# Attention scores in fp32 on 32-row groups of the array, with keys and queries masked per head on GpSimd, packed loads and experts taken two sequences at a time

## The chip, the cores and the metric

The program runs on the eight cores of one Trainium2 chip, each core on its own share of the batch, with no traffic between them. The metric is the device time of the slowest core in microseconds (us); the kernel before takes 191.56 us, the median of three runs (188.76, 191.56 and 192.54).

## What is computed

Two layers over 32 sequences of 128 tokens and 128 features, with a second set of sequences as context. Each core has four sequences. The reference, cut to what matters:

```python
# layer 0: cross attention, 16 heads of 8 features, rotary positions on queries and keys, softmax over 128 keys
x = x + _L0_xattn_ref(_layernorm(x), ctx, ctx, Wq, Wk, Wv, Wo)
# layer 0: mixture of 8 experts of width 256, top 2, all experts computed for all tokens
comb = sum(one_hot(idx) * w)                      # w: the two largest gates, normalised
h = relu(einsum('nd,edh->enh', x, W1) + b1); y = einsum('enh,ehd->end', h, W2) + b2
x = x + einsum('end,ne->nd', y, comb)
# layer 1: the same attention with biases, and key k visible to query q where q-64 <= k <= q
x = x + _L1_xattn_ref(_layernorm(x), ctx, ctx, ...)
# layer 1: feed-forward 128 -> 512 -> 128 with ternary weights, activations rounded to 8 bits per token, gelu between
x = x + _L1_ffn_ref(_layernorm(x), W1, b1, W2, b2)
```

## The kernel before

A **unit** u is one sequence in one layer: units 0 to 3 are the four sequences of layer 0, units 4 to 7 those of layer 1. Every engine has its own program, a list of calls written out by hand, and runs it strictly in that order; semaphores join the lists. The lists interleave the attention of one unit with the experts of others. SyncE issues all loads at the start, in the order in which they are needed, and the four stores at the end.

Attention of a unit goes as follows. `normalise` makes the layer norm on VectorE (the reciprocal deviation comes from GpSimd, `norm_eps` and `inverse_std`), `turn_xn` turns it on TensorE, and `project_kv` and `project_q` give queries, keys and values with tokens on partitions. VectorE rotates them (`rotate`, `rotated`, L1002 to L1014). So that bf16 matmuls give scores of fp32 precision, each query and key is then written as three bf16 parts in six rows of 8 (`high_parts`, `middle_again` on ScalarE; `rest`, `middle_parts`, `low_parts` on VectorE), which fills a slot of 64 contraction rows per head. `turn_qk` (L584) turns the 16 slots, two heads at a time, and ScalarE copies them to `QKT` (L851).

The scores are made twice. `scores(u, q)` (L600) makes four heads with queries on partitions, and `maxima` (L1045) takes each query's maximum over the keys. `scores_turned(u, q)` makes the same four heads with keys on partitions: for each head one bf16 matmul over 64 rows (L624), then one over all 128 rows that adds the negated maxima, kept in two bf16 parts (L626); in layer 1 the latter carries the mask too. ScalarE takes the exponential (`exps`, L865), `weighted` (L639) multiplies by the values with four heads side by side in 32 columns each, a column of ones giving the denominators, and `turn_o`, `divide`, `turn_on`, `project_out` and `residual` finish the unit. In layer 1 `scores` starts with a matmul of 512 columns that adds the mask (L596).

The experts run in three groups of sequences, `GROUPS = ((0, 1), (1, 2), (3, 1))` (first sequence, count). For each expert `moe_hidden` (L705) makes two hidden blocks in fp32, `moe_relu` (L898) moves them, `moe_out` (L723) makes the output, and `moe_add` (L1134) adds it, weighted, to X. `L705` and `L723` use all 128 rows. The feed-forward of a sequence (`ffn_...`) starts when its unit of layer 1 is done. Where TensorE would stand idle, at the start and at the end, the list has `keep_warm` (L532), matmuls whose result nobody reads.

An fp32 matmul stands in the trace as two matmul instructions, an fp32 transpose and a bf16 matmul as one.

Of the kernel before, what the change touches and what calls it, by code (L numbers as in the profile page):

```python
# [5 lines left out]
F32 = mybir.dt.float32  # L6
# [11 lines left out]
H = 16  # L18
# [4 lines left out]

GROUPS = ((0, 1), (1, 2), (3, 1))
NG, G = len(GROUPS), max(n for _, n in GROUPS)
GROUP_OF = [g for g, (_, n) in enumerate(GROUPS) for _ in range(n)]


GATES_TURN = 2
ADDS = E + 2  # L30
# [8 lines left out]

SLOT = 64
ROWS = 6 * DH
SPARE = SLOT - ROWS
SLOT_KEYS = S - SPARE
Q_HIGH, K_HIGH = slice(2, 5), slice(0, 3)
BOTH_HIGH, BOTH_MID = 2, 5
Q_MID, K_MID = 1, 3
Q_LOW, K_LOW = 0, 4


UNITS = 2 * B


TURNS = [
    ("qk", 0, 0), ("qk", 0, 1), ("qk", 1, 0), ("max", 0, 0), ("qk", 1, 1), ("max", 0, 1), ("qk", 2, 0),
    ("max", 1, 0), ("qk", 2, 1), ("max", 1, 1), ("max", 2, 0), ("qk", 3, 0), ("max", 2, 1), ("qk", 3, 1),
    ("max", 3, 0), ("max", 3, 1), ("qk", 4, 0), ("qk", 4, 1), ("max", 4, 0), ("max", 4, 1), ("qk", 5, 0),
    ("qk", 5, 1), ("max", 5, 0), ("qk", 6, 0), ("max", 5, 1), ("qk", 6, 1), ("max", 6, 0), ("max", 6, 1),
    ("qk", 7, 0), ("qk", 7, 1), ("max", 7, 0), ("max", 7, 1),  # L60
]

MAX_ASIDE = (0,1,6,7)
QUARTERS = 4
SCORE_BANKS = 2


SCORES = [
    ("max", 0, 0), ("max", 0, 1), ("max", 0, 2), ("max", 0, 3), ("turned", 0, 0), ("turned", 0, 1),
    ("max", 1, 0), ("max", 1, 1), ("turned", 0, 2), ("turned", 0, 3), ("max", 1, 2), ("max", 1, 3),  # L70
    ("max", 2, 0), ("max", 2, 1), ("turned", 1, 0), ("turned", 1, 1), ("max", 2, 2), ("turned", 1, 2),
    ("turned", 1, 3), ("max", 2, 3), ("turned", 2, 0), ("turned", 2, 1), ("max", 3, 0), ("max", 3, 1),
    ("turned", 2, 2), ("turned", 2, 3), ("max", 3, 2), ("max", 3, 3), ("turned", 3, 0), ("turned", 3, 1),
    ("turned", 3, 2), ("turned", 3, 3), ("max", 4, 0), ("max", 4, 1), ("max", 4, 2), ("max", 4, 3),
    ("turned", 4, 0), ("turned", 4, 1), ("turned", 4, 2), ("turned", 4, 3), ("max", 5, 0), ("max", 5, 1),
    ("max", 5, 2), ("max", 5, 3), ("turned", 5, 0), ("turned", 5, 1), ("max", 6, 0), ("max", 6, 1),
    ("turned", 5, 2), ("turned", 5, 3), ("max", 6, 2), ("max", 6, 3), ("turned", 6, 0), ("turned", 6, 1),
    ("turned", 6, 2), ("turned", 6, 3), ("max", 7, 0), ("max", 7, 1), ("max", 7, 2), ("max", 7, 3),
    ("turned", 7, 0), ("turned", 7, 1), ("turned", 7, 2), ("turned", 7, 3),
]  # L80
BIAS_ROWS = 3


def build(nc, t, out):
    ctx = ExitStack()
    with ctx:
# [10 lines left out]
        X = sb("X", [128, B, D])  # L97
        ctxT = sb("ctxT", [128, B, S])
        ident = sb("ident", [128, 128])
        identb = sb("identb", [128, 128], BF16)  # L100
        rope = sb("rope", [128, 2, 2, 2, DH])
        pick = [sb(f"pick_max{i}", [128, H, 128], BF16) for i in range(2)]
        mask = sb("mask", [128, 128], BF16)
        spare_rows = sb("spare_rows", [128, 2, SPARE], BF16)
        iota = sb("iota", [128, E])
        wqkv = [sb(f"wqkv{i}", [128, 3 * D]) for i in range(2)]
        wo = sb("wo", [128, 2, D])
        bo = sb("bo", [128, D])
# [4 lines left out]
        ones3 = sb("ones3", [3, 128], BF16)  # L113
        wg = sb("wg", [128, E])
        bg = sb("bg", [E, 1])
        w1 = sb("w1", [128, E, HID])
        b1 = sb("b1", [128, E, NCH])
        w2 = sb("w2", [128, E, NCH, D])
        b2 = sb("b2", [E, D])
        fw1 = sb("fw1", [128, F])  # L120
        fw2 = sb("fw2", [128, FC, D])
# [24 lines left out]
        rot1 = [sb(f"rot1_{i}", [128, 2 * H, DH]) for i in range(2)]  # L146
        rot2 = [sb(f"rot2_{i}", [128, 2 * H, DH]) for i in range(2)]
        qk = [sb(f"qk{i}", [128, 2 * H, DH]) for i in range(2)]
        qk_rest = [sb(f"qk_rest{i}", [128, 2 * H, DH]) for i in range(2)]
        stack = [[sb(f"stack{L}{i}", [128, 2 * H + 1, SLOT], BF16) for i in range(2)] for L in range(2)]  # L150
        QKT = [[sb(f"QKT{i}{half}", [128, 2, H // 4, 128], BF16) for half in range(2)] for i in range(2)]
        V = [sb(f"V{i}", [128, H, 32]) for i in range(4)]
        nmax = [sb(f"nmax{i}", [128, H]) for i in range(2)]
        msplit = [sb(f"msplit{i}", [128, 128], BF16) for i in range(2)]
        mT = sb("mT", [128, 2, 2, 128], BF16)
        PT = [[sb(f"PT{i}{q}", [128, 4, 128]) for q in range(QUARTERS)] for i in range(2)]
        oT = [sb(f"oT{i}", [128, 4, 128]) for i in range(2)]
        rden = [sb(f"rden{i}", [128, H]) for i in range(2)]
# [4 lines left out]
        xg = [sb(f"xg{i}", [128, G, D]) for i in range(NG)]  # L163
        xgT = [sb(f"xgT{i}", [128, G, 128]) for i in range(NG)]
        lT = [sb(f"lT{i}", [E, G, 128]) for i in range(NG)]
        logit = sb("logit", [128, G, E])
        top = sb("top", [128, G, 8])
        topi = sb("topi", [128, G, 8], U32)
        topf = sb("topf", [128, G, 8])
        carry = sb("carry", [128, 2])  # L170
        gap = sb("gap", [128, G])
        egap = sb("egap", [128, G])
        egap1 = sb("egap1", [128, G])
        w_first = sb("w_first", [128, G])
        w_second = sb("w_second", [128, G])
        pick1 = sb("pick1", [128, G, E])
        pick2 = sb("pick2", [128, G, E])
        comb = [sb(f"comb{i}", [128, G, E]) for i in range(NG)]
        gatesT = sb("gatesT", [E, G, 128])
        hid = [sb(f"hid{i}", [128, NCH, G, 128]) for i in range(2)]  # L180


        fxn = [sb(f"fxn{i}", [128, D]) for i in range(B)]
        fxr = [sb(f"fxr{i}", [128, D]) for i in range(2)]
        fxq = [sb(f"fxq{i}", [128, D], BF16) for i in range(2)]
        fxqT = [sb(f"fxqT{i}", [128, 128], BF16) for i in range(2)]
# [4 lines left out]
        hpre = [sb(f"hpre{i}", [128, F]) for i in range(B)]  # L191
# [5 lines left out]
        yout = [sb(f"yout{i}", [128, D]) for i in range(B)]  # L197


        P_ps = ps("P_ps", [128, 512])  # L200
        T_ps = ps("T_ps", [128, 512])
        T_bf = T_ps[:, :].bitcast(BF16)
        S_ps = [ps(f"S_ps{i}", [128, 4, 128]) for i in range(SCORE_BANKS)]
        O_ps = ps("O_ps", [128, 512])
        H_ps = ps("H_ps", [128, 512])
        H_bf = H_ps[:, :].bitcast(BF16)
        H2_ps = ps("H2_ps", [128, 512])
        H2_bf = H2_ps[:, :].bitcast(BF16)
        Y_ps = ps("Y_ps", [128, 512])
        Y_bf = Y_ps[:, :].bitcast(BF16)  # L210


        loaded_x = [sem(f"loaded_x{s}") for s in range(B)]
        loaded_ident = sem("loaded_ident")
        loaded_proj = sem("loaded_proj")
        loaded_rope = sem("loaded_rope")
        loaded_ctx = sem("loaded_ctx")
        loaded_fbias = sem("loaded_fbias")
        loaded_obias = sem("loaded_obias")
        loaded_identb = sem("loaded_identb")  # L220
        loaded_pick = sem("loaded_pick")
        loaded_wo = sem("loaded_wo")
        loaded_bias = sem("loaded_bias")
        loaded_gate = sem("loaded_gate")
        loaded_w1 = sem("loaded_w1")
        loaded_w2 = sem("loaded_w2")
        loaded_ffn = sem("loaded_ffn")
        loaded_layer1 = sem("loaded_layer1")
        loaded_spare = sem("loaded_spare")

        PROJ_LOADS = PICK_LOADS = FFN_LOADS = FBIAS_LOADS = W2_LOADS = 16 * 2
        LAYER1_LOADS, GATE_LOADS = 16 * 3, 16 * 4
        out_done = sem("out_done")


        consts_pool = sem("consts_pool")

        V_SET, STACK_SET, SPLIT_SET, ALL_SET = 4, 6, 8, 10
        consts_small = sem("consts_small")
        warm_ready = sem("warm_ready")  # L240
        bias_step = sem("bias_step")
        bias3_ready = sem("bias3_ready")
        wabs_ready = sem("wabs_ready")
# [1099 lines left out]
```

## Time and profile before

| | before |
|---|---|
| time, median of 3 runs | 191.56 us (188.76 to 192.54) |
| span of the profiled execution, slowest core | 189.5 us |
| spans of all eight cores | 171.1 to 189.5 us |
| TensorE busy | 178.1 us, 94% of the span, 1235 matmul instructions |
| VectorE, ScalarE, GpSimd busy | 92.3, 88.3, 32.1 us |
| loads | 5.4 MB read, done 24 us after the start |
| chain of work that ended last | 86% of it on TensorE |

The profile is that of the slowest core. TensorE's granted clock is given as a share of 2.4 GHz: 1.00 is 2.4 GHz and 0.50 is 1.2 GHz. A matmul's row in the timeline lasts until its result has left the array, and the next one starts before that; so the spacing of starts tells what a matmul costs, and the rows of the chain of work count in that way.

### The profile page before, as it was taken

How to read it: one execution, taken by the hardware profiler on the slowest of the kernel's cores; microseconds unless marked ns; L12 is line 12 of the kernel's file. 1: busy time of each engine (PE TensorE's matmuls, PEld its weight loads, DVE VectorE, ACT ScalarE, POOL GpSimd, SP SyncE). 2: the span in 40 equal slices, each digit the busy share in tenths (PEclk: the TensorE clock that was granted, in tenths of full speed). 3: DMA queues.
4: the chain of work that ended last, by engine and by line, in shares of the span. 5: the costliest groups of instructions: out<-in, count | busy, mean ns of one | idle time of the engine just before them, and what ended most of it. 6: DMA issues, size and time to landing. Idle time of an engine off the chain costs nothing.

```text
span 189.5 us, 3564 instructions; the slowest of 8 cores (171.1 to 189.5 us)
## 1 busy us (share of the span) xinstructions
PE 178.1 (94%) x1235; PEld 112.3 (59%) x1235; DVE 92.3 (49%) x335; ACT 88.3 (47%) x197; POOL 32.1 (17%) x74
## 2 busy tenths in 40 slices
PE   7479999999999999999999999999999999999663
PEld 2236656555465787688776777865545655545231
DVE  1377853530244065267466445694435114706982
ACT  3056655443433446357453446674323542148462
POOL 8171300009600041010000040004000002002200
PEclk9975965555555599999999969998555555855999
DMA  4899800000000000000000000000000000000000
GB/s 80 203 260 318 280 12 0 0 3 2 0 3 0 0 0 3 0 0 5 0 0 0 3 3 0 0 5 0 0 3 0 0 3 0 0 0 5 2 28 28
DMA packets 4666, 5.93 MB, mean 31 GB/s; under 512 B 1437, under 2 KB 3752, under 8 KB 4392
## 3 DMA queue, kind: packets, MB, share of 16 engines
q1 hardware_dynamic: 4648, 5.70, 10.8%
q8 instruction: 10, 0.16, 0.3%
q14 instruction: 8, 0.07, 0.2%
HBM read 5.44 MB, written 0.26 MB: 30 GB/s over the span
## 4 chain that ended last, share of the span: by engine, by line
PE 86%; DVE 4%; DMA 3%; ACT 2%; issue 1%; POOL 1%; SPq 1%; POOLq 0%; DVEq 0%
PE S_ps L626 13%; PE S_ps L624 13%; PE H_ps L705 9%; PE Y_ps L723 9%; PE O_ps L639 7%; PE S_ps L600 7%; PE T_ps L584 6%; PE S_ps L596 3%; PE P_ps L558 3%; PE O_ps L648 3%; DMA X<-in_x 3%; PE O_ps L660 2%; PE P_ps L567 2%; SPq L386 1%; PE O_ps L653 1%
## 5 line engine op out<-in xcount | busy, mean ns | idle before, releaser
L626 PE MATMUL S_ps<-mT,pick_max 128*128 128x128 bf16 x128 | 33.7, 263 | 0.0
L624 PE MATMUL S_ps<-QKT 64*128 64x128 bf16 x128 | 33.2, 260 | 0.0
L865 ACT ACTIVATE PT<-S_ps 128x512 f32<-128x512 f32 x32 | 19.1, 596 | 28.2 <-PE S_ps L626 28.2
L1045 DVE TENSOR_REDUCE nmax<-S_ps 128x4 f32<-128x512 f32 x32 | 21.6, 690 | 20.6 <-PE S_ps L600 20.1
L898 ACT ACTIVATE hid<-H_ps,b 128x128 f32<-128x128 f32 (+1 forms) x48 | 18.1, 402 | 17.7 <-PE H_ps L705 17.0
L705 PE MATMUL H_ps<-xgT,w 128*128 128x128 f32 (+1 forms) x96 | 21.8, 344 | 0.0
L443 POOL TENSOR_SCALAR var_eps<-moments 128x1 f32<-128x1 f32 x16 | 3.8, 240 | 105.8 <-DVE moments L972 105.5
L624 PEld LDWEIGHTS S_ps<-QKT 64*128 64x128 bf16 x128 | 12.5, 98 | 14.8 <-issue 3.5
L723 PE MATMUL Y_ps<-w,hid 128*128 128x128 f32 x128 | 20.3, 291 | 0.0
L626 PEld LDWEIGHTS S_ps<-mT,pick_max 128*128 128x128 bf16 x128 | 12.9, 101 | 12.1
L1134 DVE SCALAR_TENSOR_TENSOR X<-Y_ps,comb,X 128x128 f32<-128x128 f32 x32 | 10.5, 348 | 19.5 <-PE Y_ps L723 19.3
L851 ACT COPY QKT<-T_ps 128x1024 bf16<-128x1024 bf16 x16 | 16.2, 1010 | 5.9 <-PE T_ps L584 5.8
L723 PEld LDWEIGHTS Y_ps<-w,hid 128*128 128x128 f32 x128 | 17.5, 201 | 1.6 <-issue 0.7
L705 PEld LDWEIGHTS H_ps<-xgT,w 128*128 128x128 f32 x96 | 16.1, 214 | 1.6 <-issue 1.0
L639 PE MATMUL O_ps<-PT,V 128*32 128x128 f32 x256 | 15.1, 388 | 0.0
L600 PE MATMUL S_ps<-QKT 64*128 64x128 bf16 x128 | 14.7, 265 | 0.0
L584 PE MATMUL T_ps<-identb,stack 128*128 128x128 bf16 x128 | 13.8, 272 | 0.0
L600 PEld LDWEIGHTS S_ps<-QKT 64*128 64x128 bf16 x128 | 8.3, 112 | 8.7 <-issue 7.8
L584 PEld LDWEIGHTS T_ps<-identb,stack 128*128 128x128 bf16 x128 | 11.2, 126 | 2.4 <-issue 1.3
L639 PEld LDWEIGHTS O_ps<-PT,V 128*32 128x32 f32 x256 | 9.3, 150 | 2.7 <-issue 1.9
L558 PE MATMUL P_ps<-wqkv,ctxT 128*128 128x256 f32 x16 | 7.4, 550 | 3.0 <-ACT V L828 2.8
L451 POOL TENSOR_TENSOR rstd<-var_eps,minus_half 128x1 f32<-128x1 f32 x16 | 9.1, 569 | 1.0
(135 smaller groups left out, 229.0 us busy)
## 6 DMA issues: line engine op xcount, KB each, us to landing
w<-in_w SPq DMA_DIRECT2D x2, 1024.0 KB, 8.2
pick_max<-in_c_pick SPq DMA_DIRECT2D x2, 512.0 KB, 8.4
fw<-in_fw SPq DMA_DIRECT2D x2, 256.0 KB, 5.9
wqkv<-in_wqkv SPq DMA_DIRECT2D x2, 192.0 KB, 6.3
X<-in_x SPq DMA_DIRECT2D x4, 64.0 KB, 4.7
fb<-in_fb SPq DMA_DIRECT2D x1, 256.0 KB, 9.0
out_x<-yout SPq DMA_DIRECT2D x4, 64.0 KB, 1.6
ctxT<-in_ctxT SPq DMA_DIRECT2D x1, 192.0 KB, 5.3
```

The lines of the kernel that those rows point to most:

```text
L558: pe.matmul(P_ps[:, 256:512], ctxT[:, s, :], wqkv[L][:, D:3 * D], start=(L == 0), stop=True, skip_group_check=True)
L584: mm = pe.transpose(T_bf[:, (which * (H // 4) + i) * 128:(which * (H // 4) + i + 1) * 128], stack[L][u % 2][:, h:h + 2, :].rearrange("p a ...
L600: mm = pe.matmul(bank[:, i, :], operands[r:r + SLOT, 0, i, :], operands[r:r + SLOT, 1, i, :], start=(L == 0), stop=True, skip_group_check= ...
L624: pe.matmul(bank[:, i, :], operands[r:r + SLOT, 1, i, :], operands[r:r + SLOT, 0, i, :], start=True, stop=False, skip_group_check=True)
L626: mm = pe.matmul(bank[:, i, :], pick[L][:, 2 * j + b, :], mT[:, u % 2, half, :], start=False, stop=True, skip_group_check=True)
L639: mm = pe.matmul(O_ps[32 * c:32 * c + 32, 128 * j:128 * j + 128], V[u % 4][:, h, :], PT[u % 2][2 * half + h % 2][:, (h % 8) // 2, :], star ...
L705: pe.matmul((H_ps, H2_ps)[c][:, 0:n * 128], w1[:, e, c * 128:(c + 1) * 128], xgT[g][:, 0:n, :], start=True, stop=True).then_inc(m_h_ps, 1)
L723: mm = pe.matmul(y, hid[e % 2][:, c, b, :], w2[:, e, c, :], start=(c == 0), stop=(c == NCH - 1), skip_group_check=True)
L851: act.copy(QKT[u % 2][half][:, :, :, :], T_bf.rearrange("p (a j q) -> p a j q", a=2, j=H // 4)).then_inc(qkT_sb, 1)
L865: act.activation(PT[u % 2][q][:, :, :], score_bank("turned", u, q)[:, :, :], ACT.Exp).then_inc(exp_ready, 1)
L898: act.activation(hid[e % 2][:, c, 0:n, :], (H_ps, H2_ps)[c][:, 0:n * 128].rearrange("p (b q) -> p b q", b=n), ACT.Relu, bias=b1[:, e, c:c ...
L1045: dve.tensor_reduce(nmax[u % 2][:, 8 * half:8 * half + 8].rearrange("p (i b) -> p b i", b=2)[:, b, :], score_bank("max", u, q)[:, :, :], A ...
```

## The change

Five parts, made together.

1. **Scores in fp32.** The three-part split, `turn_qk` and the copies of it are gone. Queries and keys are projected so that features lie on partitions (`project_q`, `project_k`, each with a second projection whose columns are swapped within pairs; one multiply and one add on VectorE then rotate them). Heads are 8 partitions, four heads a group of 32. GpSimd makes `K4` and `Q4`, four copies of keys or queries side by side, each with all but one of every four heads set to zero (`mask_keys`, `mask_queries`; 128x512 fp32). `scores(u, p)` is then two fp32 matmuls of 512 columns, each over the 32 rows of one group, into two banks. `scores_turned(u, p)` is the same with Q4, followed by eight bf16 matmuls of 128 columns over 32 rows that add the maxima.
2. **The mask of layer 1** is added by matmuls over all 128 rows, two of 512 columns ahead of every `scores` and of every `scores_turned`. The biases of layer 1 and of the experts come as matmuls over three bf16 rows.
3. **Maxima and exponentials** take 1024 columns at once (two banks), so half as many instructions.
4. **Experts** run in two groups of two sequences, with four buffers for the hidden blocks and any free bank (`BANKS`, a table written by hand).
5. **Loads** are packed: eleven large ones and a few small ones in place of about 30, 4.96 MB in all; the tables `pick` (two of 512 KB) are spread on chip. `keep_warm` is left only at the start.

The core of the diff:

```diff
-GROUPS = ((0, 1), (1, 2), (3, 1))
+GROUPS = ((0, 2), (2, 2))
+            def mask_keys(u):
...
+                pool.tensor_tensor(K4[u][:, :, :], K[L][:, s, :].unsqueeze(1).broadcast_to([128, PER_ROW, 128]),
+                                   hmask.unsqueeze(2).broadcast_to([128, PER_ROW, 128]), ALU.mult
+                                   ).then_inc(k4_ready, 1)
...
+            def scores(u, p):
...
+                if L == 1:
...
+                    for i in range(2):
+                        pe.matmul(both[:, i, :], identb, maskb[:, 0, :].unsqueeze(1).broadcast_to([128, 4, 128]),
+                                  start=True, stop=False, skip_group_check=True)
+                for i in range(2):
+                    at = row_group(2 * p + i)
+                    mm = pe.matmul(both[:, i, :], Q[u][at, :], K4[u][at, :, :], start=(L == 0), stop=True,
+                                   skip_group_check=True)
+                mm.then_inc(s_ps, 1)
...
+                for i in range(2):
+                    at = row_group(2 * p + i)
+                    pe.matmul(both[:, i, :], K[L][at, s, :], Q4[u % 4][at, :, :], start=(L == 0), stop=False,
                               skip_group_check=True)
...
-                for i in range(4):
-                    j = 4 * half + i
-                    pe.matmul(bank[:, i, :], operands[r:r + SLOT, 1, i, :], operands[r:r + SLOT, 0, i, :],
-                              start=True, stop=False, skip_group_check=True)
-                    mm = pe.matmul(bank[:, i, :], pick[L][:, 2 * j + b, :], mT[:, u % 2, half, :],
-                                   start=False, stop=True, skip_group_check=True)
...
+                for j in range(PER_ROW):
+                    for i in range(2):
+                        at = row_group(2 * p + i)
+                        mm = pe.matmul(both[:, i, j * 128:(j + 1) * 128], pick[at, j, :], mT[u % 2][at, :], start=False,
+                                       stop=True, skip_group_check=True)
                 mm.then_inc(st_ps, 1)
...
+                pe.matmul(bank("y", g, e)[:, 0:n * 128], ones3[:, 0:128],
+                          bias3[:, ROW_B2 + e, :].unsqueeze(1).broadcast_to([3, n, D]), start=True, stop=False,
+                          skip_group_check=True)
```

**TensorE, the first unit.** Before, from the projection of the second sequence to the second head of `scores_turned(0, 0)`; the numbers behind the tiles are buffers and banks:

```order
L558 MATMUL P_ps<-wqkv0,ctxT 128x256
L540 MATMUL P_ps<-ident,xn1 128x128
L600 MATMUL S_ps0<-QKT01 128x128 x4
L584 MATMUL T_ps<-identb,stack01 128x128 x8
L600 MATMUL S_ps1<-QKT01 128x128 x4
L610 MATMUL H2_ps<-identb,msplit0 32x128
L567 MATMUL P_ps<-wqkv0,xnT1 128x128
L624 MATMUL S_ps0<-QKT00 128x128
L626 MATMUL S_ps0<-mT,pick_max0 128x128
```

L624 and L626 then alternate, 16 pairs a unit. Now, from the turned maxima of unit 0 to the second half of its `scores_turned`; PS is all of PSUM:

```order
L675 MATMUL PS<-pack_d,msplit 128x128
L619 MATMUL PS<-xnT0,pack_c 128x128 x2
L567 MATMUL PS<-pack_a,xn1 128x128
L691 MATMUL PS<-Qmasked0,K0 128x512 x2
L700 MATMUL PS<-mT0,pick 128x128 x8
L663 MATMUL PS<-Kmasked1,Q1 128x512 x4
L619 MATMUL PS<-xnT1,pack_c 128x128 x2
L663 MATMUL PS<-Kmasked2,Q2 128x512 x4
```

The alternation is gone: two fp32 matmuls and eight bf16 ones stand for eight heads, and all of them use 32 rows.

**GpSimd, the start.** Now, from the first layer norm on, with the semaphores that each instruction waits for:

```order
L428 TENSOR_TENSOR rstd<-var_eps,minus_half 128x1 [waits consts_small,var_ready0]
L408 MEMSET ones3 3x256
L408 MEMSET absmax 128x8
L408 MEMSET V1 128x512 x4
L413 CAST pick<-pack_c 128x512 [waits loaded_c]
L438 TENSOR_TENSOR Kmasked0<-K0,pack_c 128x512 [waits k_ready]
L449 TENSOR_TENSOR Qmasked0<-Q0,pack_c 128x512 [waits q_ready]
L457 CAST bias_parts<-biases 15x128 [waits loaded_bias]
```

Before, this engine had no 128x512 work between the second layer norm and the ternary weights, and the first scores did not wait for it. Now `scores(0, 0)` waits for `Kmasked0`, which stands behind four memsets and a cast.

## Rows read from the trace of the kernel before

**Rows 1.** Page: busy us by engine, and TensorE's granted clock in 40 slices.

```profile
PE 178.1 (94%) x1235; PEld 112.3 (59%) x1235; DVE 92.3 (49%) x335; ACT 88.3 (47%) x197; POOL 32.1 (17%) x74
...
PEclk9975965555555599999999969998555555855999
```

**Rows 2.** Cores: span from first to last instruction, mean granted clock.

```profile
core 0: 189.5 us, clock 0.756
...
core 2: 171.1 us, clock 0.880
```

**Rows 3.** Stretches of the slowest core: busy time by engine, granted clock, DMA share, GB/s.

```profile
0.00:10.00 10.00, 6.07 (x18) 2.21 (x18) 2.77 (x10) 2.02 (x4) 5.39 (x22) 1.00 0.65 151
10.00:20.00 10.00, 9.28 (x54) 5.61 (x55) 8.08 (x25) 6.13 (x15) 3.66 (x10) 0.66 0.97 282
```

**Rows 4.** Groups of TensorE instructions: line, tiles, shapes, count, busy us, mean ns.

```profile
L626 PE MATMUL S_ps<-mT,pick_max 128*128 128x128 bf16 x128 | 33.7, 263 | 0.0
L624 PE MATMUL S_ps<-QKT 64*128 64x128 bf16 x128 | 33.2, 260 | 0.0
```

**Rows 5.** Timeline of TensorE at 1.2 GHz: start, us, instruction.

```profile
48.80 0.29 PE L624 MATMUL S_ps<-QKT 64*128 64x128 bf16 x1
49.02 0.29 PE L626 MATMUL S_ps<-mT,pick_max 128*128 128x128 bf16 x1
```

**Rows 6.** Timeline of TensorE at 2.4 GHz.

```profile
21.09 0.23 PE L624 MATMUL S_ps<-QKT 64*128 64x128 bf16 x1
21.25 0.23 PE L626 MATMUL S_ps<-mT,pick_max 128*128 128x128 bf16 x1
```

**Rows 7.** Chain of work in order of time: start, us until the next starts, instructions.

```profile
17.91 0.55 PE S_ps L600 x8
...
30.50 0.54 PE S_ps L600 x4
...
47.85 1.01 PE O_ps L639 x16
...
81.46 1.01 PE O_ps L639 x32
...
84.51 0.89 PE Y_ps L723 x8
...
86.52 0.86 PE H_ps L705 x4
...
90.48 0.45 PE T_ps L584 x8
```

**Rows 8.** Chain of work at 2.4 GHz: a mask matmul, four heads' scores, another mask.

```profile
94.82 0.22 PE S_ps L596
95.04 0.33 PE S_ps L600 x4
95.36 0.32 PE S_ps L596
```

**Rows 9.** Groups of VectorE and GpSimd instructions, columns as in rows 4.

```profile
L1045 DVE TENSOR_REDUCE nmax<-S_ps 128x4 f32<-128x512 f32 x32 | 21.6, 690 | 20.6 <-PE S_ps L600 20.1
L451 POOL TENSOR_TENSOR rstd<-var_eps,minus_half 128x1 f32<-128x1 f32 x16 | 9.1, 569 | 1.0
L499 POOL TENSOR_TENSOR X<-X,bo 128x128 f32<-128x128 f32 x4 | 1.8, 453 | 6.0 <-DVE xn L977 6.0
L487 POOL TENSOR_SCALAR wclip<-wtmp 128x512 f32<-128x512 f32 x2 | 3.9, 1940 | 0.2
```

**Rows 10.** Timeline: a normalisation beside GpSimd's memset, and one without.

```profile
4.36 0.53 POOL L439 MEMSET stack<- 128x528 bf16 x1
4.45 0.81 DVE L977 TENSOR_SCALAR xn<-X,moments,rstd 128x128 f32<-128x128 f32 x1 [1.27 <-POOL rstd L451]
...
9.92 0.35 DVE L977 TENSOR_SCALAR xn<-X,moments,rstd 128x128 f32<-128x128 f32 x1
```

**Rows 11.** Timeline: what follows the last weighted values.

```profile
173.20 1.04 PE L532 MATMUL P_ps<-warm 128*128 128x512 bf16 x2
```

More of the change, by code:

```diff
@@ L84, in build @@
+PACK_OF = {name: p for p, parts in PACKS.items() for name, _ in parts}
 def build(nc, t, out):
@@ L152, in build @@
[L152 to L158, printed above, removed]
+        ktmp = [sb(f"ktmp{j}", [128, 2, n * 128]) for j, (_, _, n) in enumerate(KEYS)]
@@ L179, in build @@
[L179 to L186, printed above, removed]
+        xg = [sb(f"xg{s}", [128, D]) for s in range(B)]
+        xgT = [sb(f"xgT{g}", [128, n, 128]) for g, (_, n) in enumerate(GROUPS)]
@@ L369, in adds_before, with unseen, run_of @@
-        def adds_before(e):
-            return e + (e > GATES_TURN) + (e > GATES_TURN + 1)
-        def gate_base(g):
-            return sum(GATE_STEPS + 2 * m for _, m in GROUPS[:g])
+        reached = {}
+        def unseen(eng, s, v):
+            new = v > reached.get((id(eng), s.name), 0)
+            if new:
+                reached[id(eng), s.name] = v
+            return new
         def sequence(u):
             return u // B, u % B
+        def run_of(L, s):
+            return next(j for j, (other, first, n) in enumerate(KEYS) if other == L and first <= s < first + n)
@@ new lines, in expert, with added, banks_of, bank @@
+        def expert(g, e):
+            return g * E + e
+        def added(g, e):
+            first, n = GROUPS[g]
+            return first * E + (e + 1) * n
+        def banks_of(use, first):
+            return range(first, first + 2) if use[0] in WIDE else (first,)
+        def bank(*use):
+            b = next(first for other, first in BANKS if other == use)
+            return PS[:, b * 512:(b + len(banks_of(use, b))) * 512]
+        def freed(use):
+            kind, i = use[0], use[1:]
+            if kind in ("xn", "q", "max", "turned", "mt", "o"):
+                u = i[0]
+                pair = u * PAIRS + (i[1] if len(i) > 1 else 0) + 1
+                return {"xn": (xnT_sb, u + 1), "q": (q_turning, u + 1), "max": (max_ready, pair),
+                        "turned": (exp_ready, pair), "mt": (mT_sb, u + 1), "o": (x_done, u + 1)}[kind]
+            if kind == "hid":
+                return m_h_sb, (expert(*i) + 1) * NCH
+            if kind == "y":
+                return m_y_added, added(*i)
+            return {"k": k_turning, "v": v_sb, "gate": m_logit_sb, "ws": wstep, "fx": f_xqT_sb, "fh": f_hpre,
+                    "ft": f_hqT_sb, "fy": f_out}[kind], i[0] + 1
@@ L380, in build, with held_before @@
+        def held_before(use):
+            at = next(n for n, (other, _) in enumerate(BANKS) if other == use)
+            for b in banks_of(*BANKS[at]):
+                before = [other for other, first in BANKS[:at] if b in banks_of(other, first)]
+                if before:
+                    yield freed(before[-1])
         block = ctx.enter_context(nc.Block())
@@ L630, in weighted @@
[L630 to L642 removed]
+                    layer1_ready()
```

1573 lines of the change are left out of this document (795 added, 778 removed), and 6 rows, old and new, of the table BANKS.

## The prediction

> **What bounds the kernel now.** I read the page first: TensorE is busy 94% of the span, VectorE and ScalarE below 50% [rows 1]. TensorE is full of work, so the question is what its instructions cost. The clock line answers half of it: in its first quarter and in most of the second half the digit is 5, 1.2 GHz, and it is 9 in the middle, where the experts run [rows 1]. The view of the cores says the same: core 0 takes 189.5 us at a mean clock of 0.756 and core 2 takes 171.1 us at 0.880 [rows 2]. The program is the same, so 18 us are clock alone. A mean of 0.756 is 49% of the span at 1.2 GHz, one of 0.880 is 24%.
>
> The groups of instructions give the other half: `scores_turned` (L624, L626) takes 33.7 + 33.2 = 66.9 us, more than a third of the span, for 256 small matmuls [rows 4]. Their starts are 0.22 us apart at 1.2 GHz [rows 5] and 0.16 us at 2.4 GHz [rows 6]. 128 columns alone are 0.107 and 0.053 us. So each waits 0.11 us at either clock. The four fp32 expert outputs of L723, which in twos add onto the same columns, take 0.89 us, 0.22 each, which is four passes of 128 columns and no pause [rows 7]. The pause is therefore not that of adding onto fresh columns. What differs is that L624 uses 64 rows and L626 uses 128, so I take it as the price of changing the rows in use; the changed kernel's K and pick matmuls both use 32 and don't pay it. The Trainium skill, TensorEngine Tiling (Array Packing), Tiling Modes, says that changing the tiling mode drains the engine; the trace agrees, with 0.11 us a change.
>
> **What the change costs and saves on TensorE**, at 2.4 / 1.2 GHz.
>
> Before, the scores of a unit: 32 x 0.16 / 0.22 turned, 16 matmuls of `scores` at 0.33 / 0.54 for four [rows 7, 8], two `turn_qk` at 0.45 [rows 7] and twice that, and 0.3 / 0.4 for the maxima's turns: 7.6 / 11.5 us.
>
> After: an fp32 matmul of 256 columns takes 0.43 us (two in 0.86) [rows 7], so one of 512 takes 0.86, and 1.7 at the low clock. Two in different row groups: the trace has no fp32 pair in row groups, so the cost is between 0.86 (side by side) and 1.72 (one by one). The nearest row is `scores` itself: eight matmuls over two groups of 64 rows take 0.55 us where four in one group take 0.54 [rows 7]. The value columns, fp32 in four column groups, too: 16 matmuls in 1.01 us at 2.4 GHz and 8 at 1.2 [rows 7], where one by one they would be 3.4. I take side by side: 0.9 / 1.8 with one pause. Eight picks over two groups are shaped like those eight of `scores`: 0.35 / 0.55. A unit is then 2 x 0.9 + 2 x 1.25 = 4.3 / 8.3 us. The gain is 3.3 / 3.2 us a unit, 26 us for eight at either clock.
>
> Given back: projections make five fp32 blocks of 128 columns a unit, not three: 2 x 0.22 x 8 = 3.5 / 7. Layer 1 has 32 mask matmuls for 16, at 0.22 each [rows 8]: 3.5 / 7. They use 128 rows ahead of 32, which adds a pause each time; the second mask in the row takes 0.32, not 0.22 [rows 8]: 16 times 0.1, 2 us. The experts' bias rows are 16 x 0.11, less the turned gates that go: 1 / 2. Net gain on TensorE: 16 us at 2.4, 8 us at 1.2 GHz.
>
> **Off the path.** On VectorE the parts of the split go and the maxima stay (0.69 us for 512 columns [rows 9], at most 1.38 for 1024, I take 1.2). ScalarE loses the copies of the split. Both stood below 50%, and TensorE hides what is left, about 5.5 and 3.5 us a unit beside its 8.
>
> **The start.** Now the first score starts at 17.9 us [rows 7]. After the change the queue on GpSimd decides: four memsets of 0.53 [rows 10] stand behind the first layer norm, which ends near 4.4 [rows 10], so they end at 6.6. Pack c ends 725 KB of loads; the first 10 us now move 151 GB/s and the next 282 [rows 3], so it is in between 4.6 and 7.0. Then the cast, 0.6. The mask is a multiplication of 128x512: above a memset of that size (0.53) [rows 10] and below the slowest operation of that size (1.94); its kind at 128x128 takes 0.45, so 512 cost at most 1.8 [rows 9]. I take 1.5. First score: 6.6 + 0.6 + 1.5 = 8.7, with the hops 9.5. That is 8 us earlier. But behind it GpSimd makes masks for units 1 to 3 only at 16, 19 and 22 us (two of 1.5 us a unit, and three layer norms and the bias parts ahead of them); TensorE stands idle near 5 us there. Left: 4 us (bounds 0 and 8).
>
> **The queue behind.** Twelve masks (18 us), three norms of some 0.8 (0.57 and a shorter one) and the bias parts (4.5 us together) and six ternary steps (at most 1.94 each, 11.6, I take 8) [rows 9] stand ahead of the first layer norm of the experts, which so can't start before 7.2 + 18 + 4.5 + 8 = 38 us; TensorE needs it near 43 to 47. At 1.94 us a mask it is 43. Hidden, but not by much.
>
> **The end.** From the last weighted values (173.2) to the end of the span are 16.3 us [rows 11], a chain over all engines. It stays; two feed-forwards come together in it and `keep_warm` is gone: +1.
>
> **The sum**, two ways. From core 2 of before: 171.1 - 16 - 4 + 1 = 152 at a clock of 0.88. From stages at 2.4 GHz: a unit is 4.3 + 1.0 weighted + 6 blocks x 0.22 + 7 turns x 0.11 + 0.5 of pauses = 7.9 us. Start 9.5; layer 0 with the keys and values of layer 1: 4 x 7.9 + 3.4 = 35, plus 5 idle and 4 for a low clock in the loading: 53.5. Experts 16 x (0.86 + 0.89 + 0.11) + 1.5 = 31.3, plus 3 for the gates: 88. Layer 1: 4 x 7.9 + 7 masks + 2 pauses, less 2.6 made before, 38, plus 3 idle: 129. End 17: 146. One sixth of layer 1 and the experts at the low clock on the slowest core: +5, 151. The clock is the choice in it: I say it will be like core 2's or better, since it fell where turned pairs left two thirds of the time without columns (0.053 of 0.16 us) and rose in the experts' fp32 matmuls, which follow without a gap, and the new scores follow so too. Of a span of 151 and a median 1% above the profiled run: **152.5 us**.
>
> **Rivals.**
> - *The clock stays low in attention.* New scores use 64 of 128 rows at a time; if the chip counts such work as little, both attention stages run at 1.2 GHz. A unit is then 8.3 + 2.0 + 2.6 + 1.5 + 0.5 = 14.9 us: 9.5 + 4 x 14.9 + 7 + 3 + 34 + 4 x 14.9 + 14 + 2 + 17 = 206 us, slower than before. In one stage or for parts of both: 165 to 190. It decides from about 85% of both stages. For it: 1.2 GHz stood through both in core 0. Against: core 2.
> - *Row groups one by one.* 32 pairs x 0.86 = +27: 179 us. Against it are the rows with side-by-side work; for it only that none is fp32 by rows.
> - *GpSimd is the bound* until the experts. A mask at 3 us moves their layer norm to 56: 160 us. The engines can also hold each other up: a normalisation beside a memset took 0.81 us, not 0.35 [rows 10]. Eight such waits of up to a mask in the start are 0 to 6 us more. The Trainium skill, SBUF — State Buffer, Who interferes with whom, has GpSimd and VectorE share a port pair under an exclusive lock; by that rule the waits would last up to a whole mask each, the 6 us.
> - *Nothing comes of it*: low clock in one stage and GpSimd late together, 188 to 195.
>
> **How the numbers follow.** Forecast (138 to 164 us) 0.64; GpSimd 0.06; a low clock in parts, 165 to 188, 0.12; row groups one by one 0.08; no change 0.03; low clock in both stages 0.07. The range 138 to 182 leaves out the last two and some of the third. "Same" means within 2%, about what this measurement can tell. Faster 0.90, same 0.03, slower 0.07.
>
> **What would show it.** L691 and L663: starts of the two groups' matmuls near each other, a pair in 0.9 us at 2.4 GHz. L700 at 0.05 or less each, no 0.11 pause. First L663 near 9.5 us. The mask on GpSimd at 1.5 us, and its queue reaching the experts' first norm by 43. Granted clock 0.85 or more on the slowest core. TensorE busy near 120 us. The prediction is wrong if L663 takes 1.7 at 2.4 GHz, or if the clock line shows 5 through layer 1.

## The result, and the profile after

The changed kernel takes 145.2 us (median of 4 runs, 144.66 to 146.42), the kernel before, run beside it, 190.28 us (188.76 to 192.54): 0.763 of before, 95% interval 0.755 to 0.772. The forecast was 152.5 us with a range of 138 to 182. Ranges here and below cover every run of a kernel; in the longest of them (165.73 us, in experiment 7) the four cores of one die were granted a clock of 0.75 to 0.77 and the others 0.87 to 0.93.

The page of the changed kernel: span, busy time of the engines, granted clock in 40 slices.

```profile
span 144.6 us, 2603 instructions; the slowest of 8 cores (140.1 to 144.6 us)
...
PE 128.3 (89%) x987; PEld 78.7 (54%) x988; DVE 78.1 (54%) x240; ACT 52.9 (37%) x106; POOL 51.0 (35%) x100
...
PEclk9999999955599999999999999999999999996555
```

TensorE is still the busy engine, but with 50 us less than in [rows 1]. Its clock line has changed most: 5 stood in 17 of the 40 slices and stands now in three early and three at the end. The stretches of the slowest core (columns as in [rows 3]) say the same in numbers:

```profile
20.00:30.00 10.00, 9.64 (x74) 4.77 (x68) 8.82 (x17) 2.48 (x4) 5.86 (x8) 0.95 0.01 3
30.00:40.00 10.00, 10.00 (x101) 6.42 (x101) 1.72 (x6) 3.29 (x5) 8.55 (x6) 0.54 0.01 2
...
130.00:145.00 15.00, 5.83 (x36) 3.26 (x36) 9.14 (x38) 6.35 (x11) 1.36 (x3) 0.55 0.07 19
```

The groups that took the place of [rows 4] and [rows 9] (columns as there):

```profile
L691 PE MATMUL PS<-Qmasked,K 32*128 32x512 f32 x64 | 19.7, 702 | 0.0
L1081 DVE TENSOR_REDUCE nmax<-PS 128x8 f32<-128x1024 f32 x16 | 19.3, 1220 | 7.1 <-PE PS L663 7.1
...
L663 PE MATMUL PS<-Kmasked,Q 32*128 32x512 f32 x64 | 15.1, 638 | 1.3 <-DVE Q L1075 1.0 <-issue 0.3
...
L449 POOL TENSOR_TENSOR Qmasked<-Q,pack_c 128x512 f32<-128x512 f32 x8 | 8.3, 1041 | 18.0 <-DVE Q L1075 18.0
...
L700 PE MATMUL PS<-mT,pick 32*128 32x128 bf16 x128 | 6.7, 226 | 0.0
```

Both score products and the picks are 19.7 + 15.1 + 6.7 = 41.5 us of TensorE; L624 and L626 alone were 66.9, a good part of them at the low clock. The chain of work, in order of time, shows what each step costs (start, us until the next starts):

```profile
25.00 1.06 PE PS L691 x4
26.05 0.22 PE PS L700 x8
...
31.33 2.01 PE PS L691 x4
...
66.82 0.21 PE PS L802
67.03 1.09 PE PS L807 x8
...
87.98 0.54 PE PS L659 x2
88.52 1.06 PE PS L663 x4
...
122.83 1.06 PE PS L717 x32
123.91 0.59 ACT oT L924
```

An fp32 matmul is two instructions, so x4 is a pair in two 32-row groups. A pair of 512 columns takes 1.06 us; at 1.2 GHz it takes 2.01. Eight picks take 0.22, which is two groups of four side by side and no pause among them (eight one by one would be 0.43). Against these stands a cost that was not foreseen: the bias of an expert (L802, 3 rows) takes 0.21 us for 256 bf16 columns, and L807 behind it takes 1.09, which was 0.89 as L723 in [rows 7]. The two masks of 512 columns in layer 1 (L659) take 0.43 to 0.54.

The start, in the timeline of GpSimd, VectorE and TensorE (start, us, instruction, in brackets the idle time before it and what ended it):

```profile
4.44 2.19 DVE L1030 TENSOR_SCALAR xn<-pack_a,moments,rstd 128x128 f32<-128x128 f32 x1 [1.09 <-POOL rstd L428]
...
4.65 1.90 POOL L408 MEMSET V<- 128x512 f32 x4
...
9.63 1.14 PE L663 MATMUL PS<-Kmasked,Q 32*128 32x512 f32 x8 [0.98 <-DVE Q L1075]
10.70 0.49 PE L636 MATMUL PS<-pack_e,pack_b 128*128 128x128 f32 x2
```

The first scores start at 9.63 us, which were at 17.91 [rows 7]. x8 is four matmuls, both halves of a unit back to back in all four row groups, and they take 1.07 us, no more than a pair. The normalisation took 2.19 us beside the memsets, and ended 0.1 us after they did.

### The profile page after: what moved, and what is told of

Its sections match the earlier page's. It is cut to its first block, busy times and chain, and to the rows that moved or that the text cites. A ratio compares the mean times of both kernels' runs of the same rounds, so it can differ in the third digit from the quotient of the medians.

```text
span 144.6 us, 2603 instructions; the slowest of 8 cores (140.1 to 144.6 us)
## 1 busy us (share of the span) xinstructions
PE 128.3 (89%) x987; PEld 78.7 (54%) x988; DVE 78.1 (54%) x240; ACT 52.9 (37%) x106; POOL 51.0 (35%) x100
## 4 chain that ended last, share of the span: by engine, by line
PE 77%; DVE 13%; POOL 3%; ACT 3%; issue 2%; POOLq 0%; DVEq 0%; ACTq 0%
PE PS L807 12%; PE PS L691 12%; PE PS L789 10%; PE PS L663 8%; PE PS L717 6%; DVE nmax L1081 4%; PE PS L619 3%; PE PS L659 3%; PE PS L598 3%; PE PS L700 2%; PE PS L687 2%; PE PS L726 2%; PE PS L802 2%; PE PS L743 2%; DVE xn L1030 2%
## 5 line engine op out<-in xcount | busy, mean ns | idle before, releaser
L915 ACT ACTIVATE P<-PS 128x1024 f32<-128x1024 f32 x16 | 16.4, 1027 | 23.7 <-PE PS L700 23.6
L1081 DVE TENSOR_REDUCE nmax<-PS 128x8 f32<-128x1024 f32 x16 | 19.3, 1220 | 7.1 <-PE PS L663 7.1
L691 PE MATMUL PS<-Qmasked,K 32*128 32x512 f32 x64 | 19.7, 702 | 0.0
L955 ACT ACTIVATE hid<-PS,pack_f 128x256 f32<-128x256 f32 x32 | 13.5, 471 | 15.3 <-PE PS L807 8.6
L807 PE MATMUL PS<-pack_h,hid 128*128 128x128 f32 x128 | 18.5, 288 | 0.0
L807 PEld LDWEIGHTS PS<-pack_h,hid 128*128 128x128 f32 x128 | 15.5, 191 | 2.6 <-issue 0.8
L663 PE MATMUL PS<-Kmasked,Q 32*128 32x512 f32 x64 | 15.1, 638 | 1.3 <-DVE Q L1075 1.0
L789 PE MATMUL PS<-xgT,pack_g 128*128 128x256 f32 x64 | 15.6, 382 | 0.0
L789 PEld LDWEIGHTS PS<-xgT,pack_g 128*128 128x128 f32 x64 | 11.4, 191 | 1.2
L717 PE MATMUL PS<-P,V 128*32 128x128 f32 x256 | 10.8, 313 | 0.0
L717 PEld LDWEIGHTS PS<-P,V 128*32 128x32 f32 x256 | 7.7, 125 | 2.1 <-ACT P L915 0.8
L691 PEld LDWEIGHTS PS<-Qmasked,K 32*128 32x128 f32 x64 | 5.2, 198 | 5.3 <-issue 4.3
L663 PEld LDWEIGHTS PS<-Kmasked,Q 32*128 32x128 f32 x64 | 4.3, 183 | 5.2 <-issue 3.9
```

The source lines that it names most:

```text
L663: mm = pe.matmul(both[:, i, :], Q[u][at, :], K4[u][at, :, :], start=(L == 0), stop=True, skip_group_check=True)
L691: pe.matmul(both[:, i, :], K[L][at, s, :], Q4[u % 4][at, :, :], start=(L == 0), stop=False, skip_group_check=True)
L717: mm = pe.matmul(bank("o", u)[32 * i:32 * i + 32, 128 * r:128 * r + 128], V[L][:, s, h, :], P[u % 4][:, h, :], start=True, stop=True, skip ...
L789: mm = pe.matmul(bank("hid", g, e)[:, c * n * 128:(c + 1) * n * 128], w1[:, e, c * 128:(c + 1) * 128], xgT[g][:, :, :], start=True, stop=T ...
L807: mm = pe.matmul(bank("y", g, e)[:, b * 128:(b + 1) * 128], hid[expert(g, e) % HID_BUFFERS][:, c, b, :], w2[:, e, c, :], start=False, stop ...
L915: act.activation(P[u % 4][:, 8 * p:8 * p + 8, :], bank("turned", u, p).rearrange("p (h q) -> p h q", h=8), ACT.Exp).then_inc(exp_ready, 1)
```

## The experiments

The kernel before ran beside each group of runs, with a median of 192.21 us (experiments 1, 2, 4 and 5), 190.41 (four starts in 3, and 6 to 8) and 191.26 us (one start in 3, and 9 to 11).

**1 and 2. What are the 0.11 us?** The theory says: a change of the rows in use. Both edits make the rows of L624 and L626 alike, one with 64, one with 128, and leave count and columns alone; both change what is computed, as the expectations say.

```diff
-    mm = pe.matmul(bank[:, i, :], pick[L][:, 2 * j + b, :], mT[:, u % 2, half, :],                       # e1, L626
+    mm = pe.matmul(bank[:, i, :], pick[L][r:r + SLOT, 2 * j + b, :], mT[r:r + SLOT, u % 2, half, :],
-    pe.matmul(bank[:, i, :], operands[r:r + SLOT, 1, i, :], operands[r:r + SLOT, 0, i, :],               # e2, L624
+    pe.matmul(bank[:, i, :], operands[:, 1, i, :], operands[:, 0, i, :],
```

> The kernel before, with one edit: L626 takes 64 rows, like L624, and not 128. It so leaves out the maxima and mask entries that lie in the other 64 rows; count and columns of the matmuls stay. If the 0.11 us ahead of each of the 256 small matmuls is the price of changing the rows in use, the starts come 0.11 us or less apart and 256 x 0.11 = 28 us go: 160 to 168 us for about 190. If it is the price of adding onto columns just written, or of the bf16 after fp32, nothing changes (within 2 us). If the clock falls further since less of the engine works, it could lose: 190 to 200.

> The kernel before, with the opposite edit: L624 takes all 128 rows, like L626. It adds a second head's product to each turned score, so the sums are others; count and columns stay. By the theory of the rows in use the pause goes here as well, with all 128 rows: 160 to 168 us, the same as with 64 rows in both. By a price of 64-row matmuls alone (small ones slow in themselves) this one gains and that with 64 rows in both does not. By a price of fp32 or of adding, neither does.

Measured: 141.85 us (141.25 to 142.91) and 139.15 us (137.79 to 139.27). The pause goes in both, in the timeline of the one with 64 rows and of the one with 128:

```profile
101.20 0.23 PE L624 MATMUL S_ps<-QKT 64*128 64x128 bf16 x1
101.26 0.22 PE L626 MATMUL S_ps<-mT,pick_max 64*128 64x128 bf16 x1
101.32 0.22 PE L624 MATMUL S_ps<-QKT 64*128 64x128 bf16 x1
```

```profile
99.83 0.22 PE L626 MATMUL S_ps<-mT,pick_max 128*128 128x128 bf16 x1
99.89 0.22 PE L624 MATMUL S_ps<-QKT 128*128 128x128 bf16 x1
99.95 0.22 PE L626 MATMUL S_ps<-mT,pick_max 128*128 128x128 bf16 x1
```

Starts are 0.06 us apart, one matmul's columns, where they were 0.16 and 0.22 [rows 5, 6]. So the pause is the price neither of 64 rows nor of adding, but of the change of rows. The pause was sized rightly, the time was not: 28 us were expected and 50 to 53 came. The rest is the clock, in the page's line and the view of the cores of the kernel with 128 rows:

```profile
PEclk9999965589999999999999999999999999999999
...
core 0: 132.8 us, clock 0.997
core 1: 137.3 us, clock 0.963
```

**3. The same, without leaving anything out.** The order alone makes most changes go: four matmuls of L624, then four of L626, so 2 changes a quarter and not 8.

```diff
     pe.matmul(bank[:, i, :], operands[r:r + SLOT, 1, i, :], operands[r:r + SLOT, 0, i, :],
-              start=True, stop=False, skip_group_check=True)
+              start=True, stop=False, skip_group_check=True)      # e10; start=(i == 0) in e11
+for i in range(4):
+    j = 4 * half + i
     mm = pe.matmul(bank[:, i, :], pick[L][:, 2 * j + b, :], mT[:, u % 2, half, :],
```

> The kernel before with its order alone changed: in a quarter the four matmuls of L624 stand ahead of the four of L626, where they took turns. Nothing is left out, and the result is the same. The rows in use then change 2 times in a quarter and not 8: by a price of 0.11 us a change, 6 x 32 = 192 changes fewer, 21 us. If the clock then rises as it did where all pauses went (0.76 to 0.96 on the slowest core), some 15 to 20 us come on top: 150 to 158 us. If the clock needs nearly all pauses gone, only the 21: 168 to 172. By a price that belongs to the 64-row matmuls or to the adding ones, not to the change, the order gives nothing: 190.

> The kernel before with four matmuls of L624 and then four of L626 (as in e10_fours), and the start flag on the first of the four alone. In e10_fours each of the four started its own 128 columns of one PSUM bank, and three of four heads came out without the sum of the two. If a start clears the marks of the whole bank, the first one's is enough and the later ones write onto cleared marks, so the full sums come out: the whole computation. The time is that of e10_fours, 144 to 148 us, since the flag changes no instruction's length. If marks belong to the columns written, the three without a start add onto what the bank held, and the sums come out otherwise.

Measured: 146.26 us (145.81 to 147.48) with four starts, 146.23 us (145.73 to 147.24) with one; ratio of the latter to before 0.779, 0.773 to 0.784. The rows of the latter (L628 is L626, two lines lower), and its clock line:

```profile
61.07 0.39 PE L624 MATMUL S_ps<-QKT 64*128 64x128 bf16 x4
61.40 0.40 PE L628 MATMUL S_ps<-mT,pick_max 128*128 128x128 bf16 x4
```

```profile
PEclk9999955557999999999999999999999999999869
```

Four matmuls take 0.33 us: one pause and four times 0.055. So 192 pauses of 0.11 us, 21 us, went by the order of two lines of code, and the other 24 are put down to the clock: with no key masks, no row groups, no packed loads this kernel comes within 1 to 3% of the rebuilt one (1.3% beside it in one group of runs, 146.26 and 144.43 us; 2.4% by the ratios 0.779 and 0.760). The size expected for the case in which the clock follows (150 to 158) was too cautious. What each of the five parts of the change is worth beyond this order no run tells; they were not built apart.

The two runs differ in what they compute. With a start on each of the four the output is wrong, against what was expected of it; with the start on the first alone it is that of the reference. What fits both is that three heads of four lost the product of L624, as the picks overwrote it: a start then clears the marks of more than its own 128 columns. The Trainium skill, PSUM — Partial Sum Buffer, The four PSUM rules, says that it clears those of the whole 2 KiB bank; the two runs agree (four blocks of 128 fp32 columns are 2 KiB), though they don't show which heads were lost.

**4. Do two row groups work side by side?** Both matmuls of a pair of L663 go to one group; L691 stays as the control.

```diff
-                    at = row_group(2 * p + i)      # scores, L662
+                    at = row_group(2 * p)
```

> The kernel after, with both matmuls of a pair of L663 in the same 32-row group (the second head group's scores are computed from the first's rows, so the maxima are others). If two row groups work side by side, each of the 16 pairs now costs its second matmul: at 0.86 us at 2.4 GHz 16 x 0.86 = 14 us on TensorE at most, and less where the two halves of a unit overlap (a pair in one group beside a pair in another, 1.8 us for four where it was 1.07, or + 0.75 a unit): so 151 to 159 us, and a pair alone takes 1.8 us in the chain where it takes 0.96. If the engine takes matmuls of different row groups one by one, nothing changes: 145 us.

Measured: 187.96 us (187.30 to 188.50). The chain in layer 1, at 2.4 GHz and then at 1.2, and the page's clock line:

```profile
96.81 0.43 PE PS L659 x2
97.24 1.91 PE PS L663 x4
...
102.56 3.71 PE PS L663 x4
```

```profile
PEclk9999999555599999999999556998555555567555
```

A pair takes 1.91 us and not 1.06: 0.85 more, as expected, and side by side is shown. But 16 times 0.85 are 14 us at most (where both halves of a unit stand together, in layer 0, four matmuls take 1.91 for 1.07, so it is nearer 10), and 43 came. The clock, on the slowest core 0.773 where it had been 0.919, fell after stretches in which one group of 32 rows works alone, and stayed at 1.2 GHz through most of layer 1. Ahead of its falls in layer 1 stand runs of such pairs; more than that these runs don't tell apart. These pairs follow one another with hardly a gap between their columns, and still the clock fell: so gaps are not all that goes with a low clock. In the first unit the four matmuls took 3.79 us in the chain, where the clock row says 1.00. It was not these matmuls alone: from 7.6 to 18.1 us all of TensorE's took about twice their time (four of L598 0.85 us at 7.64, and 0.45 in the changed kernel's trace). That stretch ran at the pace of 1.2 GHz, which the clock row misses; on cores 0, 4 and 5 the row says 0.57 to 0.59 over 10 to 20 us.

**5. The price of the bias rows.** The bias rows are padded with zeros from 3 to 128 rows, and so are the ones that they are multiplied with, so that every bias matmul (L595, L614, L633, L742, L775, L802) uses the rows of its neighbours.

```diff
-        bias3 = sb("bias3", [3, BIAS_ROWS, D], BF16)
-        ones3 = sb("ones3", [3, 2 * 128], BF16)
+        bias3 = sb("bias3", [128, BIAS_ROWS, D], BF16)      # one memset to zero on GpSimd
+        ones3 = sb("ones3", [128, 2 * 128], BF16)
```

> The kernel after, with the bias rows and the ones they are multiplied with padded with zeros from 3 to 128 rows; the result is the same, and GpSimd gets one memset more. If each bias matmul of L802 and the four of L807 behind it pay the pause of 0.11 us for a change of rows (into 3 rows and out of them, and the load of weights can't be done ahead), an expert's output takes 1.0 us and not 1.30: 16 x 0.3 = 4.8 us, some of them in a stage where TensorE waits, and up to 1 more at the values, 139.5 to 142 us for 145.2. If a bias row costs only its 256 columns (0.11 us at 2.4 GHz) nothing is gained: 144.5 to 146, since the same columns go through.

Measured: 138.33 us (138.07 to 138.63), beside 192.21 for the kernel before. The same step of the chain (L807 is L802, L812 is L807):

```profile
65.33 0.11 PE PS L807
65.44 0.89 PE PS L812 x8
```

1.00 us an expert for 1.30, with 125 rows of zeros more in each of these matmuls. The query projections of layer 1 gain too (two biases and two fp32 blocks, 0.85 us before, now 0.61 in three units and 0.72 in one), and all in all TensorE's busy time falls from 126.3 us (second measurement of the changed kernel) to 119.0. The 7 us are some 1 us more than the most that was expected. Two changes of rows would be 0.22 us an expert and 0.30 went; what the rest is isn't settled.

**6. The changed kernel again,** as the measure for the next two.

> The changed kernel itself, beside the others of this group on one chip: 145 us, 0.76 of before. It is the measure for the small steps of the next two.

Measured: 144.43 us (143.87 to 147.00), ratio 0.760 (0.755 to 0.765).

**7. Four row groups in layer 1.** For units 4 to 6 the four masks come first, then the four matmuls of both halves.

```diff
-            moe_hidden(1, 7); scores(4, 0); scores(4, 1); scores(5, 0); scores(5, 1); moe_out(1, 6)
+            moe_hidden(1, 7); scores_joint(4); scores_joint(5); moe_out(1, 6)
-            scores(6, 0); scores(6, 1); turn_o(4)
+            scores_joint(6); turn_o(4)
```

> The kernel after, with the scores of both halves of units 4, 5 and 6 issued together: all four mask matmuls of L659 first (128 rows), then the four of L663 in four 32-row groups. If four row groups work side by side as in layer 0 (1.07 us for four, 0.96 for a pair), each unit saves one pair, 0.9 to 1.0 us, and two changes of rows, 0.2: 3 x 1.1 = 3.3 us, 141 to 142.5. If a pair in its own time is hidden behind VectorE (nmax of the first half now starts later, by 0.4 + 0.1), about 1 us: 144. If the four groups beside each other gain nothing after masks, 145.

Measured: 145.39 us (143.16 to 165.73), ratio 0.759 (0.735 to 0.782): no difference shown. On TensorE the saving is there, in the timeline of core 3 (L681 is the mask, L686 the scores):

```profile
84.75 1.03 PE L681 MATMUL PS<-pack_j,pack_d 128*128 128x512 bf16 x4
85.71 1.14 PE L686 MATMUL PS<-Kmasked,Q 32*128 32x512 f32 x8
86.78 1.04 PE L681 MATMUL PS<-pack_j,pack_d 128*128 128x512 bf16 x4
...
90.71 0.23 PE L698 MATMUL PS<-pack_d,msplit 128*128 128x128 bf16 x1 [0.64 <-DVE msplit L1122]
```

2.03 us a unit where two times 1.60 stood. But TensorE then waits for the maxima (0.64 us here, none there before); over 90 to 110 us it was busy 18.5 of 20 us, which was 20. TensorE gets ahead of VectorE and waits for it, as the second case of the expectation had it in kind.

**8. The low clock at the end.** 23 matmuls on constants fill TensorE's waits in the tail.

```diff
-            ffn_up(3); ffn_turn_h(2); ffn_turn_h(3); ffn_down(2); ffn_down(3)
+            ffn_up(3); warm_tail(14, f_out, 2)
+            ffn_turn_h(2); ffn_turn_h(3); warm_tail(2, f_out, 2); ffn_down(2); ffn_down(3)      # 7 more ahead of these
```

> The kernel after, with 23 matmuls on constants added where TensorE waits in the last feed-forwards (nothing reads them). If the low clock of the last 12 us costs the time of its matmuls (0.61 us for four at 1.2 GHz, 0.40 at 2.4) and these hold it up, 1 to 2 us go: 143 to 144. If the tail is a chain over VectorE and ScalarE in which TensorE has little, it is the same or slower by the matmuls that get in the way: 145 to 147.

Measured: 146.16 us (144.62 to 151.56), so no gain is shown, though its clock line has no 5 left in the tail:

```profile
PEclk9959955999999999999999999999999999999999
```

The traces tell more than the medians. This is the start of the last weighted values (L724 is L717) in the chain of this kernel, with the span of the same core:

```profile
121.89 1.05 PE PS L724 x32
...
core 1: 142.8 us, clock 0.964
```

From there to the end are 20.9 us with the clock held up. In the changed kernel they are 21.8 (from 122.83 in its chain above to 144.6), and both hold within 0.4 us on all eight cores of each, those of experiment 6 included. The tail did get 0.9 us shorter, nearly what the first case expected; but the last weighted values began 118.7 to 121.8 us into the span here and 118.7 to 120.2 in the changed kernel, and this spread hides it. The tail is a chain over VectorE and ScalarE: the low clock in it, some 14 of the changed kernel's 23 us at 1.2 GHz (clock 0.919 over 144.6 us), costs about 0.9 us.

**9. The memsets at the start.**

```diff
-            norm_eps(0, 0); inverse_std(0, 0); constants(5); constants(6); constants(7); constants(8)
-            constants(9); constants(10); spread_pick(); mask_keys(0)
+            norm_eps(0, 0); inverse_std(0, 0); constants(5); constants(6)
+            spread_pick(); mask_keys(0)      # constants 7 to 10 (V) stand behind mask_queries(3)
```

> The kernel after, with the four memsets of V (1.9 us on GpSimd at 4.6 us) moved behind the masks of layer 0. If a memset on GpSimd holds VectorE's normalisation L1030 (2.18 us beside them, 0.35 before), it takes 0.35 again and TensorE's first turn comes at 5.0 and not 6.8 us. The first score then waits for pack c (its cast started at 6.8), so of the 1.8 us at most 1 is left at the first score: 143.5 to 144.5 for 144.4. If the 2.18 us are that of the data or of a wait inside the instruction, its length stays.

Measured: 144.39 us (142.53 to 151.19), ratio 0.763 (0.752 to 0.773), which does not differ from the changed kernel's. The timeline shows the step itself:

```profile
5.30 0.35 DVE L1030 TENSOR_SCALAR xn<-pack_a,moments,rstd 128x128 f32<-128x128 f32 x1 [0.99 <-POOL rstd L428]
...
7.02 0.61 POOL L413 CAST pick<-pack_c 128x512 bf16<-128x512 f32 x1 [1.47 <-DMA pack_c<-in_pack_c]
...
9.20 1.94 PE L663 MATMUL PS<-Kmasked,Q 32*128 32x512 f32 x8
```

The normalisation takes 0.35 us again, so the memsets held it for 1.84; then pack c is waited for, and the first score comes 0.4 us earlier. The loads differ as well: pack a, which the statistics wait for, was there at 3.79 us on this core and at 2.84 in the changed kernel's trace, so the 0.4 us are not a clean measure. A long wait went, and the loads behind it kept the time.

**10 and 11. What adds up.** The padded bias rows with the late memsets; and these two with the joint scores.

> The kernel after with the bias rows on 128 rows (e4_bias128, 138.3 us) and the memsets late (e5_memset_late): 137 to 138.5 us if the two add up. It should beat both kernels.

> As e12_both, and with the scores of both halves of units 4 to 6 issued together (e7_joint). Alone that took 1.2 us a unit off TensorE's instructions and gave nothing at the end. With the bias rows cheaper TensorE has more slack, so again nothing: 137 to 139. If TensorE bounds the stage after all, 134 to 136.

Measured: 137.18 us (136.65 to 138.26), ratio 0.732 (0.725 to 0.739), and 135.63 us (135.29 to 137.11), ratio 0.725 (0.711 to 0.739). Both beat both kernels; that the joint scores add something is likely by the medians, but the intervals overlap. Nor is it shown that the late memsets add to the padding: padding alone had 138.33 us, in another group of runs. The page of the last one:

```profile
span 134.1 us, 2607 instructions; the slowest of 8 cores (130.8 to 134.1 us)
...
PE 117.2 (87%) x987; PEld 76.5 (57%) x988; DVE 76.3 (57%) x240; ACT 52.7 (39%) x106; POOL 51.9 (39%) x101
```

## Why the forecast came out 7 us high

**The pause** was read rightly: 0.11 us for each change of rows, at either clock, and nothing for adding (experiments 1, 2, 3). That the picks would not pay it holds: eight in 0.22 us, 0.35 forecast.

**Row groups side by side** holds (experiment 4), at 1.06 us a pair (0.9 forecast). Missed, to the kernel's gain: four groups side by side, 1.07 for what was put at 2 x 0.9 in layer 0. A turned half is 1.06 + 0.22 = 1.28 (1.25 forecast). A unit of layer 0 is so 1.1 + 2.6 = 3.7 us at best for 4.3.

**The bias rows** are the term that was mis-sized most: 16 x 0.11 was taken for L802, its columns alone, though the prediction's own rule says that 3 rows between 128 and 128 are two changes. On L802 and L807 16 x 0.30 come on top by the padded kernel, and with the other biases 7 us in all. This is most of what TensorE was busy beyond the 120 us forecast (128.3). **The masks** of layer 1 had their pauses in the sum: 0.43 to 0.54 us a pair of them, and 0.54 was forecast (2 x 0.22 + 0.1).

**The stages**, by the chain of the slowest core: layer 0 to 49.7 us (53.5 forecast); experts from there to 95.2, less some 8.2 us of layer 1's scores and projections among them, 37.4 us (34.5); layer 1, with those 8.2, 36.9 (41); from the last weighted values at 123.9 to the end 20.7 (17). The sum of the forecast, 146, lies 1.4 us above the 144.6 measured, but out of misses that cancel: idle time of TensorE put too high (5 + 3 us; between the first scores and 25 us it waited 1.25 + 0.33 + 0.36), the bias rows and the tail too low. In the tail two feed-forwards come together: TensorE waits 3.6 us once for `hq`, and +1 was 4.4.

**The clock** is where the 7 us are. 5 us were added for an expected clock of 0.88, and 1% on top; the slowest core ran at 0.919, the others at 0.927 to 0.954, and of the time at 1.2 GHz 14 us are in the tail, where it costs 0.9. In layer 0 the loss put at 4 us is there: 10 us at a clock of 0.54. In layer 1 and the experts there is none, and the 5 us fall away. The direction, that the clock would rise as the gaps between the columns went, is right; its reason was drawn from one core of the kernel before and its size from that core's clock. The reason is not the whole of it: in experiment 4 the clock fell with columns that follow nearly without a gap, over 32 rows at a time. Nor could the argument from gaps tell that pairs in two row groups would keep the clock and pairs in one would not; that the first stood in the kernel was in that respect luck.

**How much was clock.** By [rows 2] core 0 stood 92 us at 1.2 GHz (49% of 189.5) and core 2 41 us (24% of 171.1); 18.4 us over 51 make 0.36 us lost for each. All at 2.4 GHz the kernel before would take 189.5 - 33 = 156 us. The cores of experiment 2 near clock 1.00 took 133, and those of experiment 3 (one start) at 1.00 took 138: 23 and 18 us of pauses. Of the 44 us from 189.5 to the 145.4 of the latter's slowest core some 18 are so pauses and some 26 clock. Experiment 4 bears the price out: its slowest core stood 61 us more at 1.2 GHz than the changed kernel's (84 and 23), and 11 more at the start at that pace; 72 x 0.36 = 26 us, and with 10 to 14 for the matmuls 36 to 40 of the 41 us between the two spans. These shares are worked out, not measured apart, and what sets the clock is not shown by any run here, only what it went with.

**GpSimd.** A mask took 1.04 us, not 1.5. Its queue was through at 38.6 us all the same, for a forecast of 38, as it had waited for VectorE's keys and queries in between: a figure that came out by two misses. It then waited 6.2 us for VectorE's moments, ahead of the experts' first norm at 44.8: hidden, as forecast. VectorE's maxima took 1.22 us (1.2). The normalisation beside the memsets was 1.84 us longer, which is all four memsets and not one. The Trainium skill, SBUF — State Buffer, Who interferes with whom, has the two engines share a port pair under an exclusive lock, held for the whole of an instruction. That the one holds the other up, trace and experiment 9 agree; that it lasts longer than one memset (four take 1.90 us) is what the trace shows beyond this.

**The rivals.** GpSimd was not the bound. Neither rival on TensorE took place in the changed kernel, but experiment 4 shows how near they lie, together: serial pairs in half the scores and a low clock made 188 us, where serial pairs everywhere were put at 179. The rival was priced without the clock that came with it.

## What to carry to other kernels

Read the spacing of starts of small matmuls against their columns, and where it is larger see whether the rows in use change from one to the next; each change cost 0.11 us here, at either clock, and padding 3 bias rows away took 0.30 us for the two around them. Order the list so that matmuls with the same rows stand together, or pad a small operand with zeros: the first gave 45 us in the kernel before, the second 7 in the changed one, each by a few lines. When such gaps are priced, put a second term for the granted clock beside the pauses, and try the plain reorder before the rebuild.

## What had not been expected of the hardware

- Removing 192 to 256 pauses of 0.11 us gave 44 to 53 us; on some cores the clock rose to 1.00 (in the profiled execution before: 0.756 to 0.880).
- Four fp32 matmuls of 32 rows and 512 columns in four row groups take 1.07 us at 2.4 GHz, two in two groups 1.06 (0.96 in places), two in one group 1.91.
- With pairs of L663 in one 32-row group the clock fell to 1.2 GHz through most of layer 1 (0.773 on the slowest core); with pairs in two groups it did not.
- With a start flag on each of four 128-column blocks of one PSUM bank, and the adding matmuls behind all four, the output was wrong; one start on the first block served all four.
- Padding a bf16 bias matmul from 3 to 128 rows made it and its neighbours faster, 1.30 to 1.00 us.
- Holding the clock up in the tail made the tail 0.9 us shorter, of some 14 us at 1.2 GHz, and the kernel not measurably faster.
- A stretch of 11 us ran at half pace on TensorE while the clock row said 1.00 (experiment 4): the length of a known matmul is the second witness.
